# Global attention's scores in 32-row tiles, four PSUM banks a step

### What is the reference?

```python
xn = layernorm(x)
# branch A: global causal attention, 16 heads of 8 features
rx = rotate(xn); q = rx @ Wq.T; k = rx @ Wk.T; v = xn @ Wv.T
a = softmax(where(causal, q @ k.T, -inf) / sqrt(8)) @ v      # per head
a = a @ Wo.T + bo
# branch B: two layers on xn
for l in range(2):
    h = shift_token(y)                                        # y = xn at first
    q, k, v = split(h @ wqkv[l])                              # 8 heads of 64
    q, k = xpos(l2norm(q) * qs, l2norm(k) * ks)
    y = y + softmax(windowed(q @ k.T)) @ v @ wo[l]            # window of 64, looks one back
    h = layernorm(shift_token(y)) * lg + lb
    p, g = split(h @ w1[l] + b1[l])                           # 341 each
    y = y + (p * gelu(g)) @ w2[l] + b2[l]
x = x + a + y
```

### Which lines change?

Masked keys are made for four places in place of eight, so that 32 rows of queries (four heads) meet one copy. The matmuls of two doubles of branch A are issued as one step at the second one's time: first eight mask matmuls on 64-row tiles, then the score matmuls on 32-row tiles, four row tiles into four banks, all for the upper 64 queries and then all for the lower 64. The float32 columns of two doubles stay the same in total: with 128 keys in half as many matmuls of twice the columns (up to 512), with 256 keys in as many as before of 128 or 256 columns. The doubles of 256 keys take their heads in another order. The eight banks form one pool: a double takes a pair of neighbours, a single step one bank. The whole timetable has new numbers, and so the order of steps on each engine is new (only two entries of it are shown).

```diff
@@ -16,6 +16,7 @@
 HA, DA = 16, 8
+KSLOTS = 4
@@ -54,7 +55,7 @@
-    head = np.stack([(row // DA % HB == h) / np.sqrt(DA) for h in range(HB)], 1)
+    head = np.stack([(row // DA % KSLOTS == h) / np.sqrt(DA) for h in range(KSLOTS)], 1)
...
-PERIOD = 16232
+PERIOD = 16451
 TIMES = {
...
-    "mask_k": (8480, 9233, 10473, 10923),
+    "mask_k": (7486, 9140),
...
-    "scores": (11242, 11748, 14150, 14666, 14763, 15182, 15363, 15429, 16237, 16716, 17176, 18871, 8386, 12805, 13336,
-        13732, 19951, 20565, 21182, 21899),
+    "scores": (11226, 11490, 13543, 13552, 14908, 15047, 15912, 15982, 17219, 17292, 19074, 19255, 8417, 11981, 12613,
+        13055, 21057, 22208, 22673, 23285),
...
@@ -174,8 +175,7 @@
     return [step[1:] for step in sorted(steps)]
 
 
-DOUBLE_BANKS, SINGLE_BANKS = ("double0", "double1"), ("single0", "single1", "single2", "single3")
-BANKS = DOUBLE_BANKS + SINGLE_BANKS
+BANKS = 8
 DOUBLES = ("scores", "proj_qk", "up")
 
 
@@ -194,7 +194,7 @@
 
     if d < A_DOUBLES:
         u, j = divmod(d, 6)
-        return ("a", 2 * u, 4 * j, 4, P, d // 2) if j < 2 else ("a", 2 * u + 1, 2 * (j - 2), 2, T, d // 2)
+        return ("a", 2 * u, 4 * j, 4, P, d // 2) if j < 2 else ("a", 2 * u + 1, 4 * (j % 2) + 2 * (j // 2 - 1), 2, T, d // 2)
     return "b", (d - A_DOUBLES) % TILES, 0, 4, P, d - A_DOUBLES
 
 
@@ -206,7 +206,7 @@
 
     if name == "values":
         return TIMES["evac_ob"][k - A_DOUBLES] if k >= A_DOUBLES else TIMES["evac_oa"][k // 2]
-    return max(TIMES[by][3 if by == "mask_k" else k] for by in EMPTIED_BY[name])
+    return max(TIMES[by][1 if by == "mask_k" else k] for by in EMPTIED_BY[name])
 
 
 class Plan:
@@ -221,17 +221,29 @@
                 self.number[name, i, k] = len(order)
                 order.append((i, k))
         self.turn = {}
-        count, fills, free_from = dict.fromkeys(BANKS, 0), dict.fromkeys(BANKS, 0), dict.fromkeys(BANKS, -1)
+        count, fills, free_from, last = [0] * BANKS, [0] * BANKS, [-10 ** 9] * BANKS, [None] * BANKS
         for key in self.steps["tensor"]:
             name, i, k = key
             if name == "values" and not opens_output(k) or name not in EMPTIED_BY and name != "values":
                 continue
-
-            bank = min(DOUBLE_BANKS if name in DOUBLES else SINGLE_BANKS, key=lambda n: free_from[n])
-            free_from[bank] = i * PERIOD + emptied_at(name, k)
-            count[bank] += 1
-            fills[bank] += name != "values"
-            self.turn[key] = (bank, count[bank], fills[bank])
+            n = self.pair_of_banks(free_from) if name in DOUBLES else self.one_bank(free_from, i * PERIOD + TIMES[name][k])
+            taken = range(n, n + (2 if name in DOUBLES else 1))
+            after = sorted({last[m] for m in taken} - {None})
+            count[n] += 1
+            fills[n] += name != "values"
+            self.turn[key] = (n, after, count[n], fills[n])
+            for m in taken:
+                free_from[m], last[m] = i * PERIOD + emptied_at(name, k), (n, count[n])
+
+    @staticmethod
+    def pair_of_banks(free_from):
+
+        return min(range(0, BANKS, 2), key=lambda n: max(free_from[n:n + 2]))
+
+    @staticmethod
+    def one_bank(free_from, now):
+
+        return min(range(BANKS), key=lambda n: (2 if free_from[n] > now else free_from[n ^ 1] <= now, free_from[n]))
 
     def nth(self, name, i, k=0):
         return self.number[name, i, k] + 1
@@ -331,11 +343,10 @@
 
         IDENT = table("ident")
 
-        bank = {name: ctx.enter_context(nc.psum_tensor("ps_" + name, [P, 1024 if "double" in name else 512], F32))
-                for name in BANKS}
-
-        filled = {n: sem("filled_" + n) for n in BANKS}
-        emptied = {n: sem("emptied_" + n) for n in BANKS}
+        two_banks = [ctx.enter_context(nc.psum_tensor(f"ps{n}", [P, 1024], F32)) for n in range(BANKS // 2)]
+
+        filled = [sem(f"filled{n}") for n in range(BANKS)]
+        emptied = [sem(f"emptied{n}") for n in range(BANKS)]
 
         x_loaded = [sem("x_loaded0"), sem("x_loaded1")]
         first_loaded, projection_loaded, tables_loaded = sem("first_loaded"), sem("projection_loaded"), sem("tables_loaded")
@@ -360,21 +371,26 @@
         x_view = x.rearrange("(i b) (h p) e -> i p (b h) e", b=PAIR, p=P)
         out_view = out.rearrange("(i b) (h p) e -> i p (b h) e", b=PAIR, p=P)
 
+        def bank(name, i, k=0):
+
+            n = plan.turn[name, i, k][0]
+            return two_banks[n // 2][:, 0:1024] if name in DOUBLES else two_banks[n // 2][:, n % 2 * 512:n % 2 * 512 + 512]
+
         def take(e, name, i, k=0):
 
-            n, count, _fills = plan.turn[name, i, k]
+            for n, count in plan.turn[name, i, k][1]:
+                e.wait_ge(emptied[n], count)
+            return bank(name, i, k)
+
+        def full(e, name, i, k=0):
+            n, _after, _count, fills = plan.turn[name, i, k]
+            e.wait_ge(filled[n], fills)
+            return bank(name, i, k)
+
+        def taken(e, name, i, k=0):
+
+            n, _after, count, _fills = plan.turn[name, i, k]
             e.wait_ge(emptied[n], count)
-            return bank[n]
-
-        def full(e, name, i, k=0):
-            n, _count, fills = plan.turn[name, i, k]
-            e.wait_ge(filled[n], fills)
-            return bank[n]
-
-        def taken(e, name, i, k=0):
-
-            n, count, _fills = plan.turn[name, i, k]
-            e.wait_ge(emptied[n], count + 1)
 
         def fills(name, i, k=0):
@@ -384,7 +400,7 @@
 
         def nth_masked(i, k):
 
-            return sum(n < 3 for _i, n in plan.named["mask_k"][:nth("mask_k", i, k)])
+            return sum(n < 1 for _i, n in plan.named["mask_k"][:nth("mask_k", i, k)])
 
         def tokens(t):
             return slice(t * P, (t + 1) * P)
@@ -718,10 +732,10 @@
                 elif name == "mask_k":
                     b = full(dve, "k_a", i)
                     if i:
-                        full(dve, "scores", i - 1, 8 + k)
+                        full(dve, "scores", i - 1, 9 + 2 * k)
                     for p in (2 * k, 2 * k + 1):
                         ins = dve.tensor_scalar(KMA[:, p, :, :], by_sequence(b[:, :]), table("head")[:, p:p + 1], None, ALU.mult)
-                    ins.then_inc(empties("k_a", i) if k == 3 else masked_keys_ready, 1)
+                    ins.then_inc(empties("k_a", i) if k == 1 else masked_keys_ready, 1)
                 elif name == "sines":
                     layer, t = divmod(k, TILES)
                     q = tile_slot(i, k)
@@ -929,58 +943,70 @@
                         n = (INNER if name == "turn_k" else 0) + c * P
                         ins = pe.transpose(b[:, c * P:(c + 1) * P], AN[:, tile_slot(i, k) % 3, n:n + P], IDENT)
                     ins.then_inc(fills(name, i, k), 1)
+                elif name == "scores" and k < A_DOUBLES:
+
+                    if k % 2 == 0:
+                        continue
+                    _kind, t, _h0, heads, keys, _o = attention_of(k)
+                    s0 = 0 if keys == P else heads * (k % 6 // 2 - 1)
+                    taken(pe, "q_a", i)
+                    if s0 + heads == KSLOTS:
+                        taken(pe, "k_a", i)
+                    else:
+                        pe.wait_ge(masked_keys_ready, nth_masked(i, s0 // 2))
+                    pe.wait_ge(masks_ready, 3)
+                    two = [take(pe, "scores", i, k - 1), take(pe, "scores", i, k)]
+                    banks = {(half, j): two[j][:, half * 512:(half + 1) * 512].rearrange("p (h k) -> p h k", h=heads)
+                             for half in range(2) for j in range(2)}
+                    for j in range(2):
+                        for half, q in ((0, 0), (1, 1), (0, 1), (1, 0)):
+                            rows, out_rows = slice(64 * half, 64 * half + 64), slice(64 * q, 64 * q + 64)
+                            pe.matmul(banks[half, j][out_rows, :, keys - P:keys], IDENT_B[rows, rows],
+                                      mask("mask_a", rows, q, heads), start=True, stop=False, tile_position=(64 * half, 64 * q))
+                    for q in (1, 0):
+
+                        blocks = [slice(n * P, n * P + (64 * q + 64 if n * P == keys - P else P)) for n in range(keys // P)]
+                        for block in blocks:
+                            for j in range(2):
+                                for half in range(2):
+                                    r = 64 * half + 32 * j
+                                    ins = pe.matmul(banks[half, j][64 * q:64 * q + 64, :, block],
+                                                    QA[r:r + 32, i % 2, t * P + 64 * q:t * P + 64 * q + 64],
+                                                    KMA[r:r + 32, s0:s0 + heads, t // 2, block], start=False, stop=block is blocks[-1],
+                                                    tile_position=(r, 64 * q))
+                                if q == 0 and block is blocks[-1]:
```

(144 more changed lines are left out.)

79 lines of the change are left out of this document (7 added, 72 removed).

### Where does the old version spend its time?

The page is one execution under the profiler, slowest core; times in us unless marked ns, Lnnn a source line. Parts: engine busy times, 40 slices in busy tenths (PEclk is TensorE's granted clock), DMA queues, the critical chain, the costliest instruction groups (busy, mean ns, idle before and its releaser), DMA issues.

```text
span 1051.0 us, 29693 instructions
## 1 busy us (share of the span) xinstructions
PE 998.7 (95%) x10972; PEld 636.2 (61%) x10972; DVE 809.0 (77%) x1360; ACT 789.2 (75%) x2810; POOL 690.6 (66%) x683
## 2 busy tenths in 40 slices
PE   4999999999999999999999999999999999999986
PEld 2565566656666565765757556665666656576462
DVE  5776987868877788778887698786897778876842
ACT  3686768878688686976778786887868868697651
POOL 5765885569755797458955688556975579745650
PEclk9899999999999999999999999999999999999988
DMA  6000000000000000000000000000000000000000
GB/s 195 2 2 1 2 1 2 13 2 1 2 12 12 1 2 2 12 12 2 2 2 20 4 1 2 2 22 2 2 2 12 12 2 2 2 13 2 1 2 21
DMA packets 14936, 10.69 MB, mean 10 GB/s; under 512 B 3490, under 2 KB 14028, under 8 KB 14796
## 3 DMA queue, kind: packets, MB, share of 16 engines
q1 hardware_dynamic: 10572, 6.70, 2.2%
q10 hardware_dynamic: 4224, 2.10, 0.7%
HBM read 6.70 MB, written 2.10 MB: 8 GB/s over the span
## 4 chain that ended last, share of the span: by engine, by line
PE 65%; DVE 13%; ACT 10%; issue 7%; POOL 5%; POOLq 0%; DVEq 0%
PE ps_single L990 9%; PE ps_double L1067 8%; PE ps_double L917 8%; ACT PROB L591 7%; PE ps_double L963 7%; PE ps_single L1041 5%; PE ps_single L1074 4%; DVE NMAX L767 4%; DVE AN L745 3%; PE ps_single L930 3%; PE ps_double L953 3%; PE ps_single L1024 3%; PE ps_single L1014 2%; PE ps_single L923 2%; ACT SQ L553 2%
## 5 line engine op out<-in xcount | busy, mean ns | idle before, releaser
L591 ACT ACTIVATE PROB<-ps_double,NMAX 128x128 f32<-128x128 f32 (+1 forms) x1024 | 388.0, 417 | 55.9 <-DVE NMAX L767 50.2
L506 POOL TENSOR_TENSOR PROB<-PROB,RSUM 128x1024 f32<-128x1024 f32 x160 | 302.2, 1895 | 193.2 <-DVE RSUM L780 193.2
L591 ACT ACTIVATION_READ_ACCUMULATOR PROB<-ps_double,NMAX 128x1 f32 x1024 | 236.1, 231 | 0.0
L767 DVE TENSOR_REDUCE NMAX<-ps_double 128x8 f32<-128x1024 f32 (+1 forms) x160 | 195.0, 1218 | 49.1 <-PE ps_double L963 26.0
L990 PE MATMUL ps_single<-CONST,PROB 128*128 128x128 f32 x1280 | 186.3, 279 | 1.5 <-POOL PROB L506 1.2
L990 PEld LDWEIGHTS ps_single<-CONST,PROB 128*128 128x128 f32 x1280 | 144.7, 142 | 57.0 <-issue 45.2
L480 POOL TENSOR_TENSOR AN<-AN,T 128x1024 f32<-128x1024 f32 x64 | 151.4, 2365 | 24.3 <-DVE AN L745 24.3
L917 PE MATMUL ps_double<-WQKV,H 128*128 128x512 f32 x256 | 127.7, 622 | 13.5 <-DVE H L849 3.6
L499 POOL TENSOR_TENSOR AN<-AN,NN 128x1024 f32<-128x1024 f32 x64 | 121.7, 1902 | 5.3
L598 ACT ACTIVATE PT<-ps_single 128x512 f32<-128x512 f32 x160 | 97.4, 614 | 34.4 <-PE ps_single L990 34.3
L775 DVE COPY PT<-ps_single 128x512 f32<-128x512 f32 x160 | 107.8, 682 | 19.3 <-PE ps_single L990 17.3
(11 more groups left out here) (119 smaller groups left out, 1600.9 us busy)
## 6 DMA issues: line engine op xcount, KB each, us to landing
X<-in_L_attn_input SPq DMA_DIRECT2D x8, 256.0 KB, 2.8
out<-OUT ACTq DMA_DIRECT2D x8, 256.0 KB, 2.2
WQKV<-in_L_ffn_wqkv SPq DMA_DIRECT2D x2, 768.0 KB, 6.0
W<-in_L_ffn_w SPq DMA_DIRECT2D x2, 341.0 KB
KMA<-in_constants SPq DMA_DIRECT2D x1, 640.0 KB, 5.8
WO<-in_L_ffn_wo SPq DMA_DIRECT2D x2, 256.0 KB
CONST<-in_constants SPq DMA_DIRECT2D x1, 324.0 KB, 3.2
W<-in_L_ffn_w SPq DMA_DIRECT2D x4, 64.0 KB
```

Of the source, the lines that this page charges most:

```text
L506: pool.tensor_tensor(p, p, RSUM[:, r, 0:2 * heads, None].to_broadcast([P, 2 * heads, 1024 // (2 * heads)]), ALU.mult).then_inc(shares_read ...
L591: ins = act.activation(p, b[:, c], ACT.Exp, bias=NMAX[:, r % 4, one], accum_out=SUM[:, r % 4, one])
L767: dve.tensor_reduce(NMAX[:, double_slot(i, k) % 4, 0:2 * heads], b[:, :].rearrange("p (h k) -> p h k", h=2 * heads), AX_X, ALU.max, negate ...
```

### How long did it take before?

| | |
|---|---|
| median of three runs | 1055.06 us (1053.43 to 1055.85) |
| profiled execution, its own time | 1052.88 us |
| its span in the profile | 1051.0 us |
| PE busy / PE weight loads | 998.7 us (95%) / 636.2 us (61%) |
| DVE busy | 809.0 us (77%), of which masked keys (L723) 44.8 us in 64 instructions |
| ACT busy | 789.2 us (75%) |
| POOL busy | 690.6 us (66%) |
| granted TensorE clock of the execution | 0.986 |

### What was predicted before the run?

PE was taken to bound the kernel. Its saving of 24 to 53 us, at 65 to 72% of the chain, gave 16 to 38 us, less about 5 us for coarser steps: 1034 us expected, range 1012 to 1060.

### What happened to the run time?

Run time went down by 1.5%.

The changed kernel takes 1038.68 us (median of four runs, 1036.02 to 1040.65) where the kernel before takes 1054.24 us beside it (1053.34 to 1055.85): a ratio of 0.9849, with a 95% interval of 0.9823 to 0.9875, so 1.5% or about 16 us faster. That is clear of the noise, and smaller than 2%. The forecast was 1034 us within 1012 to 1060.

What follows compares the result with a forecast made beforehand.

Steps and rivals of the forecast that it cites:

- PE bounds the kernel: Whole kernel: PE is busy for 95% of the span and holds 65% of the chain of waits, issue 7% more.
- Two doubles cost 2.5 to 2.9 us and a paired step 1.6 to 2.1 us: Branch A's steps on PE: two doubles with gaps against one paired step sharing a gap; 0.5 to 1.1 us saved.
- 0.17 us of idle before every step: PE before a double of branch A: estimated idle gap of about 0.17 us, below the mean wait of 0.30 us.
- the case taken as the better of two: Paired scores: all eight tiles stream together, about 1.0 us; if lower queries wait for upper ones, about 1.5 us.
- The second change of tile shape: Paired step on PE, between masks and scores: an added change of tile shape, estimated at 0.17 us.
- The sum of 24 to 53 us off PE: PE's total saving over 48 paired steps, 6 a turn: 24 to 53 us.
- Only PE's share of the chain of waits, 65 to 72%: Whole kernel: PE's saving counts at its 65 to 72% share of the chain, giving 16 to 38 us.
- About 5 us go to coarser steps and four banks at once: Paired steps: PE needs four free banks, two doubles reach DVE and ACT together; about 5 us taken off.
- Halved work on masked keys is off the path: DVE: it loses half of its 44.8 us for masked keys, which is off the path.
- The way to the other side: PE: order and four-bank stalls of 1 us a step and more, queries not overlapping; about 1068 us; slower 0.16.

### Why was the prediction right, and where its steps missed?

The kernel became 1.5% faster, 1038.68 us against 1054.24 us, within the range given (1012 to 1060 us) and 16 us in place of the 21 us expected. **The main cause is that the scores of two doubles of global attention (a double is 1024 columns of scores, in two PSUM banks) stream on eight tiles of the matrix engine in about the time that one double took on four: 1.02 us for both, where one took 0.96 to 0.99 us.** With each double issued alone and all else as changed, the kernel took 1088.31 us, 50 us more. The rest of the change (32-row tiles, common pool of banks, new order, four places of masked keys) by itself costs 35 us against the kernel before.

- *PE bounds the kernel.* Right. A turn (two sequences, an eighth of the work) is 110 to 115 us of work on PE and 10 to 13 us of stall, and taking 86 us of busy time from ACT made the kernel only 9 us faster (1029.79 us).
- *Two doubles cost 2.5 to 2.9 us and a paired step 1.6 to 2.1 us, which saves 0.5 to 1.1 us.* The mechanism and the difference were right, both prices too high: 2.18 us (256 keys) and 2.40 us (128 keys) for two doubles against 1.36 and 1.58 us for a step, so 0.82 us are saved in each. The prices put 0.17 us of idle before every step, estimated from a row of the weight loads' queue, which can stand idle while matmuls stream (0.17 us at 561.24 us, where PE had no idle). On PE four transposes last 0.53 us before a double (580.38 to 580.91 us before the change) and 0.44 us before a full-size matmul (597.26 to 597.70), so the gap is 0.09 us. The terms as given would also allow 2.3 us for a step with 128 keys and a saving of 0.4 us with 256; the ranges leave this out. Upper and lower queries stream together, the case taken as the better of two. The second change of tile shape, estimated at 0.17 us, measured 0.10 us. The sum of 24 to 53 us off PE holds the 39 us that the traces show. The Trainium skill, "TensorE: Matmul & The Clock Gate", section "Part 3: Packing small matmuls — row/col tiling", says that matmuls on different tiles of the array run at once with starts some nanoseconds apart. The trace agrees: eight start within 0.05 us in a step with 128 keys and within 0.08 us in one with 256.
- *Only PE's share of the chain of waits, 65 to 72%, of this reaches the time.* This step was wrong. Unpairing put 54 us of matmul steps back by their own durations, and the time rose by 50 us. So here, where the turns repeat and the matrix engine is busy for 93 to 95% of the span, its saved work counted nearly in full, and what was lost was lost as stalls, which have to be counted on their own.
- *About 5 us go to coarser steps and four banks at once.* This term was mis-sized, and its reason was wrong. The stalls rose by 2.8 us a turn, 22 us in all. They are mostly not the paired steps' waits for four banks but, once a turn each, waits for a bank of transposes that was filled just before: 23.7 us on copies of transposed shares, of which the paired step's own are 5.0 us. With the doubles issued alone three of these four waits stood there (17.8 us), and the stall was 12.2 us a turn without the price of the tile shape, against 9.9 us before and 12.7 us after. So they come mostly with the common pool and the new order, and little with the pairing. The pool by itself, in the old order, made the kernel before 64 us slower (1117.1 us). This error and the one before nearly cancel: the share took some 12 us too much off the gain (26 us in place of 38 us in the middle of the range), and 5 us for the stalls were 17 us too few. That the total came out near was luck.
- *Halved work on masked keys is off the path.* It was not tried by itself. DVE's busy time fell by 18 us, and the run with doubles issued alone has it too and is 35 us slower than before, so by itself it can't be the source of the gain.
- *The way to the other side: the new order and the four-bank waits stall PE by 1 us and more a step.* It did not come true in the new order. With the pairs put into the old order there were 38.5 us of stall a turn and the kernel took 1237.2 us; but there one double a turn held two banks for 38 us, as its exponentials had stayed at their old place.

The Trainium skill, "TensorEngine Tiling (Array Packing)", section "Gotcha 1: PSUM Pressure", says that row tiling raises the pressure on PSUM, as different row tiles write to different banks. Here a step's four row tiles write to four banks, where two row tiles wrote to two. That doubles also stay in their banks for longer, 7.2 us in place of 5.7 us, is not shown to come from this: with each double issued alone, in two banks, they stayed for 7.7 us.

What stays open is how the stalls of the new kernel divide between its order and its pool. The new order with doubles and singles in banks of their own was not tried. Moving three stalled steps back by one neighbour each made the kernel slower (1069.56 us), as at least one step moved ahead found its own bank in use for 2.6 us; with the sums of the exponentials left out, an 11% lighter ACT left three of the four waits as they were (1029.79 us). Both speak for an order and a plan of banks that have to be found together, but neither shows how low the stalls could be.

### What carries over to other kernels?

Small contractions on disjoint row and column tiles stream together, so a step's length is that of the fullest tile: count columns of the fullest tile, not matmuls. Here the fullest tile had 512 columns in every version, and the scores took 0.96 to 1.07 us on four tiles of 64 rows, on four of 32 and on eight of 32. Price such a change in two sums that don't share a factor, the work taken from the engine that sets the pace (50 of 54 us here) and the stalls added, and look for the latter in who holds each bank when a step wants one. With a fixed order on every engine and banks handed out ahead of time, order, banks and step sizes are one design: every incomplete version of this change that was tried made the kernel slower, by 35 to 184 us.

### What did the runs show of the hardware?

The eight tiles start almost together in both orders of issue that were run. The timeline of PE with one double's scores issued first, in the windows from 565.49 us to 565.56 us and to 566.1 us:

```profile
565.50 0.67 PE L973 MATMUL ps<-KMA,QA 32*64 32x512 f32 x8
...
565.50 1.10 PE L973 MATMUL ps<-KMA,QA 32*64 32x512 f32 x16
```

Eight instructions, four of 512 columns and four of 256, have started by 565.56, and the second pass of each tile follows when that tile is free: the short ones at 565.78 to 565.81, the long ones at 565.98 to 566.01, although the last in the queue are short ones. A change of tile shape within a step (64-row masks, then 32-row scores) costs 0.10 us: from masks to scores it is 0.23 us in place of 0.13 us with 256 keys, and 0.34 us in place of 0.24 us with 128. And a bank that is filled by four transposes of 128 columns and wanted back at once costs PE 0.9 us of idle time: 0.69 us of it is the copy by DVE.
